# Counting the last batches in pairs and singly, and the steps in which their rows are scattered

**Profile.** One profiled execution on the slowest core, in us unless ns is written; L12 is line 12 of the kernel. 1 busy time (PEld: TensorE's weight loads), 2 busy tenths in 40 slices (PEclk: granted clock), 3 DMA queues, 4 the chain that ended last, 5 costly groups with the idle time before them and its releaser, 6 DMA issues.

```text
span 453.9 us, 12381 instructions
## 1 busy us (share of the span) xinstructions
PE 361.8 (80%) x4283; PEld 317.2 (70%) x4283; DVE 297.1 (65%) x856; ACT 221.9 (49%) x508; POOL 241.1 (53%) x351
## 2 busy tenths in 40 slices
PE   2443698989999899999989831699999999999600
PEld 1332487878778787778878620699999999999600
DVE  6742568898888889878867533355555555555557
ACT  2112155565655566466655510256555555555244
POOL 2835513242375674746565877056666665665600
PEclk9999999999999999999998965699999999999955
DMA  4979999999587875769671231533432333331078
GB/s 139 338 243 148 329 246 211 282 234 274 114 200 160 191 161 119 184 135 206 106 137 38 83 96 48 130 95 90 123 103 82 107 104 88 112 112 47 23 286 269
DMA packets 80259, 70.26 MB, mean 155 GB/s; under 512 B 6365, under 2 KB 68071, under 8 KB 80208
## 3 DMA queue, kind: packets, MB, share of 16 engines
q1 hardware_dynamic: 75600, 61.20, 54.1%
q0 software_dynamic: 4608, 8.40, 5.9%
HBM read 31.50 MB, written 39.26 MB: 156 GB/s over the span
## 4 chain that ended last, share of the span: by engine, by line
PE 34%; issue 27%; POOL 22%; DMA 7%; DVE 5%; SPq 3%; ACT 1%; POOLq 1%; DVEq 0%
PE bank L1387 15%; POOL slots_d L594 12%; PE bank L1351 4%; PE bank L1352 4%; PE bank L1353 4%; DMA rows<-result_d 2%; PE bank L1361 2%; DMA q_stack_d<-qp 2%; POOL kp L511 1%; POOL vare L580 1%; DVE xnA L833 1%; POOL rstdA L497 1%; DMA k_stack_d<-kp 1%; POOL rstd L583 1%; POOL qp L516 1%
## 5 line engine op out<-in xcount | busy, mean ns | idle before, releaser
L643 POOL DMA_INDIRECT result_d<-rows x80 | 78.5, 982 | 55.2 <-issue 54.9
L889 DVE TENSOR_REDUCE mr<-bank 128x4 f32<-128x512 f32 x128 | 87.2, 683 | 24.1 <-PE bank L1210 22.7
L699 ACT ACTIVATE pr<-bank 128x512 f32<-128x512 f32 x128 | 75.2, 596 | 41.0 <-PE bank L1225 40.7
L1387 PE MATMUL bank<-w,v_all 128*128 128x128 f32 x640 | 77.6, 275 | 0.0
L1387 PEld LDWEIGHTS bank<-w,v_all 128*128 128x128 f32 x640 | 74.7, 192 | 0.0
L594 POOL DMA_INDIRECT slots_d<-rows,slot x64 | 65.3, 1020 | 17.1 <-issue 16.8
L1224 PE MATMUL bank<-qs,ks 96*128 96x128 bf16 x512 | 69.0, 221 | 1.4 <-issue 1.4
L1225 PE MATMUL bank<-nT,pick 96*128 96x128 bf16 x512 | 68.9, 220 | 0.0
L1096 DVE SCALAR_TENSOR_TENSOR v_all<-bank,v_all 128x512 f32<-128x512 f32 x80 | 54.6, 690 | 21.9 <-ACT v_all L780 20.9
L780 ACT ACTIVATE v_all<-bank 128x512 f32<-128x512 f32 x80 | 47.9, 598 | 17.1 <-PE bank L1353 12.9
L1210 PE MATMUL bank<-ks,qs 96*128 96x128 bf16 x512 | 51.8, 228 | 3.5 <-DVE mr L889 2.2
(11 more groups left out here) (133 smaller groups left out, 673.6 us busy)
## 6 DMA issues: line engine op xcount, KB each, us to landing
slots_d<-empty SPq DMA_DIRECT2D x40, 264.0 KB, 7.2
qs<-q_stack_d SPq DMA_DIRECT2D x16, 384.0 KB, 5.8
ks<-k_stack_d SPq DMA_DIRECT2D x16, 384.0 KB, 7.7
rows<-slots_d SPq DMA_DIRECT2D x40, 132.0 KB, 2.9
result_d<-zeros SPq DMA_DIRECT2D x8, 512.0 KB
k_stack_d<-kp SPq DMA_DIRECT2D x8, 384.0 KB, 8.0
q_stack_d<-qp SPq DMA_DIRECT2D x8, 384.0 KB
w<-in_L_ffn_c_fc SPq DMA_DIRECT2D x9, 256.0 KB, 2.7
```

The lines of the kernel that those rows point to most:

```text
L643: pool.indirect_dma_start(result_d, bass.IndirectOffsetOnAxis(ap=br[v % (2 * NCH)][:, t, D:D + 1].bitcast(I32), axis=0), ys[v % NCH][:, t, ...
L699: act.activation(pr[c][:], bank[2 + c % 2][:], ACT.Exp, scale=SCALE).then_inc(s["ex"], 1)
L889: dve.tensor_reduce(mr[b.base % 2][:, HC * c:HC * c + HC], bank[c % 2][:].rearrange("p (h k) -> p h k", h=HC), AX.X, ALU.max).then_inc(s[" ...
L1387: mm = pe.matmul(bank[6 + i][:, t * D:(t + 1) * D], sq[i][:, f * CH + t * P:f * CH + (t + 1) * P], w2[w][:, f * D:(f + 1) * D], start=f == ...
```

**Starting point.**

| | before |
|---|---|
| time, median of 3 runs | 455.46 us (454.39 to 456.23) |
| the profiled execution, its own time | 455.69 us |
| span of that execution | 453.9 us |
| TensorE busy | 361.8 us (80%) |
| VectorE busy | 297.1 us (65%) |
| GpSimd busy | 241.1 us (53%) |
| ScalarE busy | 221.9 us (49%) |
| scatters to slots_d, L594 | 64, 65.3 us busy, 1020 ns each |
| last scatter of the first stage begins | 281.53 us |
| mean granted clock of TensorE, 260 to 270 us and 270 to 280 us | 0.73 and 0.50 |

**Task.**

```python
x = x + xattn(layernorm(x), ctx, ctx, Wq, bq, Wk, bk, Wv, bv, Wo, bo)     # 16 heads of 8
xf = layernorm(x).reshape(4096, 128)
top_logits, top_idx = top_k(xf @ w_g.T, 2)
router_probs = softmax(top_logits)
oh = one_hot(top_idx, 8)                       # first choices of all tokens, then second ones
pos = cumsum(oh transposed to (2 * 4096, 8), axis=0)
rank = sum((pos - 1) * oh)                     # place of the token at its expert
valid = rank < 1280
buf = zeros(8, 1280, 128).at[top_idx, rank].add(xf * valid)
h = square(relu(buf @ c_fc))                   # 128 -> 512
out = sum(router_probs * valid * (h @ c_proj)[top_idx, rank])
x = x + out
```

**Patch.** The first five groups of four stay; batches 20 to 27 are counted in pairs and 28 to 31 singly, so there are 13 counted units for 10. The scatters of a group of four are spread over three steps as 3, 3 and 2, those of a pair over two steps as 2 and 2, those of a single batch are issued in one step. Counted by step, the scatters are:

| step | 22 | 23 | 24 | 25 | 26 | 27 | 28 | 29 | 30 | 31 | 32 | 33 | 34 | 35 |
|---|---|---|---|---|---|---|---|---|---|---|---|---|---|---|
| before | 3 | 3 | 2 | 0 | 3 | 3 | 5 | 3 | 2 | 4 | 4 | 4 | 2 | 2 |
| after | 3 | 3 | 5 | 5 | 4 | 2 | 2 | 2 | 2 | 2 | 4 | 2 | 2 | 2 |

The write of zeros to result_d moves from steps 2, 6, 10, ... to steps 3, 7, 11, ..., which load no pair.

```diff
-    UNITS = [(G * g, G) for g in range(NG - 1)] + [(B - 4, 2), (B - 2, 1), (B - 1, 1)]
-    COUNT_STEPS = (9, 13, 17, 21, 25, 27, 30, 32, 33, 34)
+    UNITS = [(G * g, G) for g in range(5)] + [(b, 2) for b in range(20, 28, 2)] + [(b, 1) for b in range(28, 32)]
+    COUNT_STEPS = (9, 13, 17, 21, 23, 24, 26, 28, 30, 31, 32, 33, 34)
...
-                if j.base % G == 2 and 0 <= j.base < B:
+                if j.base % G == 3 and 0 <= j.base < B:
...
-            whole = {1: (0, 1, 2), 2: (3, 4, 5), 3: (6, 7)}
-            hurried = {1: (0, 1, 2, 3), 2: (4, 5, 6, 7)}
+            shares = {G: {1: (0, 1, 2), 2: (3, 4, 5), 3: (6, 7)}, 2: {1: (0, 1), 2: (2, 3)}, 1: {1: (0, 1)}}
...
                 for back in (3, 2, 1):
                     q = counted(j + (-back))
-                    if q is None:
-                        continue
-                    share = whole if q < 6 else hurried
-                    if q < 7 and back in share:
-                        scatter_unit(q, share[back])
-                    elif q >= 7 and back == 1:
-                        scatter_unit(q, range(TOP_K * UNITS[q][1]))
+                    if q is not None and back in shares[UNITS[q][1]]:
+                        scatter_unit(q, shares[UNITS[q][1]][back])
```

**Forecast.** GpSimd was taken to bound the kernel from step 28 on. 9.4 us filled less 4.2 us idle again left 5.2 us; with 2 to 3 us possibly given back, the likeliest gain was 3.5 us: 452.0 us, range 449.3 to 455.2.

**Effect.** Run time went down by 0.86%.

The changed kernel takes 451.48 us (median of 20 runs, 450.03 to 453.85) for 455.38 us before (20 runs beside them, 451.45 to 459.13): 3.9 us less, ratio 0.9914 with a 95% interval of 0.9895 to 0.9933. Every ratio in this document is estimated from the fast executions measured side by side, while a median counts all of them, so a ratio can differ by some thousandths from the quotient of the two medians beside it.

What follows compares the result with a forecast made beforehand.

Steps and rivals of the forecast that it cites:

- GpSimd paces the last steps, and only the last scatter matters: From step 28 on GpSimd bounds the kernel at 1.27 us a scatter; experts load rows only after the last scatter.
- Nine scatters brought forward take up 9.4 us of idle time: Idle time filled ahead of steps 25, 26 and 28: 1.73, 4.42 and 3.23 us, 9.4 us in all.
- Steps 24 and 25 take 7.6 us each, and step 28 comes 2 us later if TensorE's stop in step 27 goes: Steps 24 and 25 take 7.6 us for 5.33; step 28 comes about 2 us later, 5 us if the stall stays.
- Idle time of 4.2 us comes back in steps 27 to 31: Steps 27 to 31: GpSimd idles 1.5 us in each of two attention steps, 0.4 us in three shorter; 4.2 us.
- 2 to 3 us lost to the stop of TensorE or a lower clock, if either comes: If TensorE's 1.42 us issue stop returns or its clock drops after the new waits, 2 to 3 us are given back.
- The three added counts cost VectorE some 1 us each, where it waits anyway: Three added counts take some 1 us of VectorE each, in steps where it waits anyway.
- The way to a slower end: Five-scatter steps starve TensorE, its clock halves over steps 25 to 28, 5 us isn't made up: 457.5 us; slower 0.10.
- The moved zeros only spread the DMA traffic: The fills moved to other steps only spread the DMA traffic; no gain in time was given for them.
- The forecast of 3.5 us: Likeliest gain of the whole kernel, to 452.0 us; chance 0.66 of being faster by over 0.5%.
- 5.2 us: Idle time left as gain: 9.4 us filled less 4.2 us idle again in steps 27 to 31.

Runs made afterwards that it cites:

- only the early part: Against the kernel with only the counts changed: counts of steps 23 to 26 kept, tail as before the change; 455.87 us beside 456.54 us, ratio 1.0005.

**Why the prediction was right, and what of it was off.**

The main cause: in the last steps of the first stage (a step is one turn of its pipeline, for one batch) GpSimd issues scatters without a break, 1.27 us each, and the second stage starts only when the last has landed. The change fills idle time of GpSimd in steps 24 to 26 with scatters that stood at the end. Between step 24 and the last scatter GpSimd idled 10.28 us before, and 6.04 us in the second of two profiled executions of the changed kernel; the last scatter comes 4.26 us earlier by it (63.75 us for 59.49 us from step 24 on), and the median time fell by 3.9 us, from 455.38 to 451.48 us. With the new order of the scatters alone, the write of zeros left where it was, the kernel took 451.6 us beside 456.54 us and kept the whole gain.

- **GpSimd paces the last steps, and only the last scatter matters.** Right. Every kernel with the same scatters took 53.2 to 53.5 us of GpSimd beside its idle time, whatever the order. With the eight scatters of batches 16 to 19 left out the changed kernel took 447.39 us, 3.6 us less than with them, so the scatters brought forward still cost time.
- **Nine scatters brought forward take up 9.4 us of idle time.** Right in kind, and the idle time of before was 10.28 us: the sum had left out 0.39 us ahead of step 27 and 0.51 us ahead of step 31.
- **Steps 24 and 25 take 7.6 us each, and step 28 comes 2 us later if TensorE's stop in step 27 goes.** Right: 7.52 and 7.54 us in the second profile, and the stop is gone. From the L580 of step 24 to that of step 28 it takes 26.35 us for 24.51 us before, so step 28 comes 1.84 us later. In the first profile, with a low clock in step 27, it comes 3.98 us later.
- **Idle time of 4.2 us comes back in steps 27 to 31.** This term was mis-sized: 6.04 us. The two attention steps idle 1.17 and 1.75 us, as said (1.5 each). The three shorter ones had been given 0.4 us each and idle 0.69, 1.34 and 1.09 us, because they take 4.4 to 5.0 us and not 4.2.
- **2 to 3 us lost to the stop of TensorE or a lower clock, if either comes.** The price was right: a low clock in step 27 cost 2.15 us in one profile (7.03 us for 4.88 us). The second profile and the one with the zeros put back lost nothing to it. The forecast had kept 1.7 us for it, which is more than the medians leave room for; how often the loss comes in the other executions is not shown.
- **The three added counts cost VectorE some 1 us each, where it waits anyway.** About right: between 214 and 283 us its five instructions of a count were busy 6.2 us for six counts before and 8.5 us for nine in the second profile, 0.8 us each, and GpSimd paced these steps.
- **The way to a slower end: the clock halves behind the steps with five scatters and the delay is not made up.** The first half came once, with a granted clock of 0.50 from 237 to 240 us. The delay was made up even then: step 28 came 3.98 us later and the last scatter 2.13 us earlier than before, both counted from step 24.
- **The moved zeros only spread the DMA traffic.** Wrong for the kernel before: moved alone, they gave a ratio of 0.9957 (0.9923 to 0.9992), and step 27 took 5.62 us for 8.19 us without TensorE's stop of 1.42 us. Right on top of the new counts: with the zeros put back the kernel kept a ratio of 0.9886 (0.9853 to 0.9920). There TensorE waits for GpSimd in these steps and the stop does not show. The two gains are therefore not added: of the 3.23 us of idle time that GpSimd had ahead of step 28, part came from this stop, and either change takes it away.

So 5.2 us plus 0.9 us left out, less 1.8 us more in the short steps, makes the 4.3 us by which the second profile's last scatter comes earlier. Of these some 0.6 us are lost elsewhere in that execution, most of it behind the last scatter (172.8 us to the end for 172.4 us), and the medians differ by 3.9 us. The forecast of 3.5 us came near partly by luck: 0.9 us too little, 1.8 us too much and 1.7 us kept for a loss that one of three profiles shows are errors of different sign.

Neither half of the new counts gives anything by itself. With only the last eight batches counted in pairs and singly the kernel took 457.24 us beside 456.54 us: behind the last norm six scatters stood for eight, which saves 2.55 us, but the last norm came 3.18 us later, counted from step 24. With only the early part it took 455.87 us beside 456.54 us: the idle time filled in steps 24 to 26 came back ahead of steps 28 to 31, most of it in steps 29 and 30 (3.26 and 3.91 us), where no counted batch was left to scatter. What stays open is how much the zeros alone would give in more runs. What stops TensorE in step 27 was not tested by a run of its own; the traces, in the last section, point to code that lands late behind the writes and loads.

**What to carry to other kernels.**

When an in-order engine paces a stage, add up its idle time from the first change to its last instruction, in both orders: work moved into a gap pays only if the gap does not open again behind it, which needs other work ready for it there. Shortening what stands behind the last dependency is nothing if the same work is put ahead of it on the same engine. Compare two profiles stage by stage from a common instruction, and take a second profile before a single slow step is explained: here 1.5 us of the 3.0 us between two spans came from ahead of the change, while one low clock hid 2.15 us of what the change gains. And where an engine stops and the profile names no releaser, look when its last transfer of code landed.

**What the runs showed of the hardware.**

**The clock falls in other places in executions of the same kernel, and its price is the stage's.** The changed kernel had a granted clock of 0.68, 0.50 and 0.68 in the stretches from 234 to 243 us once, and of 0.87 and 0.56 from 225 to 231 us the next time, after the same wait of TensorE up to 226 us (1.54 and 1.55 us); the first time it fell only behind the next wait, of 2.36 us. The first cost 2.15 us, the second nothing, since GpSimd paced those steps. The kernel with only the early part of the new counts waited 1.57 and 2.37 us at the same two places, and its clock stayed at 1.00. The Trainium skill's page "TensorE: Matmul & The Clock Gate" (Part 1: The HAM clock gate) says that the number of matmuls at the low clock at the start of a kernel differs from run to run. In these traces the low clock differs in the same way in the middle of one.

**TensorE stops within a group of matmuls, and the traces point to late code.** The profile names no releaser for the stop, but it comes at one place: ahead of the 5570th record of TensorE, counted from the start, in all four profiles that show it, even where another instruction stands there. The profile also has a DMA queue named "instruction", which up to there carries 16 KB about once in 250 of TensorE's records. Times in us:

| kernel | its transfer lands | TensorE goes on | behind the landing | TensorE's stop |
|---|---|---|---|---|
| before | 234.41 | 235.79 | 1.38 | 1.42 |
| only the last eight batches counted anew | 234.46 | 235.70 | 1.24 | 1.69 |
| changed, eight scatters fewer | 232.51 | 233.73 | 1.22 | 0.86 |
| only the write of zeros moved | 232.77 | 234.09 | 1.32 | 0.2 |

In the other four profiles TensorE reaches that place 1.6 to 5.0 us behind the landing and does not stop. The transfer before this one had ended by 223.4 us everywhere. This one begins at 233.3 to 234.7 us in the four kernels that issue the zeros at 226 us, right behind the loads of a pair, and at 231.2 to 232.3 us in the four profiles with the zeros moved; from 228 to 231 us the profile gives a DMA share of 1.13 to 1.27 in all eight, which is all engines busy. So the stop fits a wait for code that is held up by this traffic, and it fits that moving the zeros helps only a kernel that reaches the place early. No run changed the code or its transfer alone, so this is read from the traces and not tested. The Trainium skill's page "Runtime: NRT & Kernel Launch" (Instruction fetch mechanics) says that a sequencer fetches its next block of instructions by a DMA queue of its own, mostly hidden; these traces agree with such a queue, and by this reading one fetch was not hidden.

**The begin of a kernel varies.** GpSimd's first instruction of L580 came between 70.29 and 71.78 us in eight profiles, with the same program up to there.
